# Parameter columns and step numbers spread over partitions by TensorE, output matrices loaded third and multiplied early, in a bidirectional Mamba2 and mixture-of-experts kernel

## The edit

The columns (128 x 16) are loaded as 32 rows of 64 numbers, and four products with a selecting matrix (`sown`) put them on their 128 partitions in PSUM; ScalarE copies them out. The 8 step numbers are loaded once, on 8 partitions, instead of on all 128, and two products with `owned` spread them. VectorE's selection of the step numbers is gone. The output matrices are issued ahead of the gate matrices, their product ahead of `time_steps`, into bank 1 instead of bank 0. There are 8 dummy products at the start instead of 11, and 1 instead of 3 around the turned tiles.

```diff
-STAY_WARM = (1, 2)
-WARM = 11
+SPREAD = 4
+STAY_WARM = 1
+WARM = 8
...
-        few = cut(2 * D * NHD)
-        mine = cut(D * NHD)
+        packed, few = cut(SPREAD * NCOL), cut(1)
+        sown, owned = cut(SPREAD, P), cut(2, P)
...
-        mo_ps = (bank[0][:, L:L + C], bank[5][:, 0:C])
+        mo_ps = (bank[1][:, L:L + C], bank[5][:, 0:C])
+        params_ps, steps_ps = bank[3][:, 0:NCOL], bank[2][:, 0:2]
...
-            sp.dma_start(cols, cols_d).then_inc(cols_in, 16)
+            sp.dma_start(packed[0:P // SPREAD, :], cols_d.rearrange("(a b) c -> a (b c)", b=SPREAD)).then_inc(cols_in, 16)
             sp.dma_start(inw[:, 0, :], wc_d[:, 0, P:TAPS_AT]).then_inc(inw_in[0], 16)
             for d in range(D):
+                sp.dma_start(mo_sb[halves_of[d], :, :], mo_d[:, 2 * d:2 * d + 2, :]).then_inc(mo_in, 16)
+            for d in range(D):
                 sp.dma_start(z_w[halves_of[d], :], wc_d[halves_of[d], d, 0:P]).then_inc(z_in, 16)
             sp.dma_start(inw[:, 1, :], wc_d[:, 1, P:TAPS_AT]).then_inc(inw_in[1], 16)
-            for d in range(D):
-                sp.dma_start(mo_sb[halves_of[d], :, :], mo_d[:, 2 * d:2 * d + 2, :]).then_inc(mo_in, 16)
...
+            pool.wait_ge(sown_ready, 2)
+            part = sown[0:P // SPREAD, :, :]
+            pool.affine_select(part, part, [[1, SPREAD], [-1, P]], ALU.is_equal, 0.0, base=0, channel_multiplier=SPREAD).then_inc(sown_ready, 1)
+            part = owned[0:2 * D * NHD, :, :].rearrange("p k (d r h) -> p (k d) r h", d=D, h=NHD)
+            pool.affine_select(part, part, [[-NHD, 2 * D], [0, P // D // NHD], [-1, NHD]], ALU.is_equal, 0.0, base=0, channel_multiplier=1).then_inc(sown_ready, 1)
...
                     pool.wait_ge(wdt_ready, 1)
-                    pool.wait_ge(cols_in, 16)
+                    pool.wait_ge(cols_ready, 1)
...
-            act.dma_start(few, rows_d[:, ROW_DTB:ROW_OPB].partition_broadcast(P).rearrange("p a c -> p (a c)")).then_inc(steps_in, 16)
+            act.dma_start(few[0:2 * D * NHD, :], rows_d[:, ROW_DTB:ROW_OPB].rearrange("o e -> e o")).then_inc(steps_in, 16)
...
-            act.wait_ge(cols_in, 16)
+            act.wait_ge(cols_spread, 1)
+            act.activation(cols, params_ps, ACT.Copy).then_inc(cols_ready, 1)
+            act.wait_ge(cols_spread, 2)
+            act.activation(dt_col, steps_ps, ACT.Copy).then_inc(steps_ready, 1)
+            act.wait_ge(cols_ready, 1)
...
             act.wait_ge(mo_ready, 1)
+            act.wait_ge(dt_ready, 1)
...
-            dve.wait_ge(mine_ready, 1)
-            dve.wait_ge(steps_in, 16)
-            by_step = few.rearrange("p (k e) -> p k e", k=2)
-            dve.tensor_tensor(by_step, by_step, bc(mine, 1, 2), ALU.mult).then_inc(steps_ready, 1)
-            dve.wait_ge(steps_ready, 1)
-            dve.tensor_reduce(dt_col, by_step, X, ALU.add).then_inc(steps_ready, 1)
             normal(1)
-            dve.wait_ge(cols_in, 16)
+            dve.wait_ge(cols_ready, 1)
...
+            def columns_spread():
+                pe.wait_ge(sown_ready, 3)
+                pe.wait_ge(cols_in, 16)
+                for b in range(SPREAD):
+                    ins = pe.matmul(params_ps, sown[0:P // SPREAD, b, :], packed[0:P // SPREAD, b * NCOL:b * NCOL + NCOL],
+                                    start=b == 0, stop=b == SPREAD - 1)
+                ins.then_inc(cols_spread, 1)
+
+            def steps_spread():
+                pe.wait_ge(sown_ready, 4)
+                pe.wait_ge(steps_in, 16)
+                for k in range(2):
+                    ins = pe.matmul(steps_ps[:, k:k + 1], owned[0:2 * D * NHD, k, :], few[0:2 * D * NHD, :], start=True, stop=True)
+                ins.then_inc(cols_spread, 1)
+
             def turned(s):
-                pe.wait_ge(u_ready, s * JT + JT)
                 for j in range(JT):
+                    pe.wait_ge(u_ready, s * JT + j + 1)
                     ins = pe.transpose(uT_ps[s][:, j * P:j * P + P], u[:, s * JT + j, :], ident)
                 ins.then_inc(uT_ready, 1)
...
+            def outputs_joined():
+                pe.wait_ge(mo_in, D * 16)
+                for d in range(D):
+                    part = here[d][0]
+                    ins = pe.matmul(mo_ps[d], mo_sb[part, 0, :], mo_sb[part, 1, :], start=True, stop=True)
+                ins.then_inc(mo_ready, 1)
...
+            columns_spread()
+            steps_spread()
+            keep_warm(STAY_WARM)
             turned(0)
-            keep_warm(STAY_WARM[0])
             turned(1)
-            keep_warm(STAY_WARM[1])
+            outputs_joined()
             time_steps(0)
             time_steps(1)
             conv(0, 0, xb_ps[0][:, 0:L])
             conv(0, 1, xb_ps[0][:, L:2 * L]).then_inc(xb_ready, 1)
             gates(0)
             proj_c(0)
-            pe.wait_ge(rstack_ready, S + 1)
-            pe.wait_ge(mo_in, D * 16)
-            for d in range(D):
-                part = here[d][0]
-                ins = pe.matmul(mo_ps[d], mo_sb[part, 0, :], mo_sb[part, 1, :], start=True, stop=True)
-            ins.then_inc(mo_ready, 1)
```

More of the change, by code:

```diff
@@ L129, in cut @@
             return v
-        cols = cut(NCOL)
+        params = cut(NCOL + 2)
+        cols, dt_col = params[:, 0:NCOL], params[:, NCOL:NCOL + 2]
         rows = cut(NROW)
@@ L146, in bidirectional_mamba_moe @@
         c1, c2, shift = cut(BT), cut(BT), cut(BT)
-        dt_col = cut(2)
         minus_a = cut(2)
@@ L222, in bidirectional_mamba_moe @@
         w_in = [sem(f"w_in{i}") for i in range(NSTAGE)]
-        init_done, warm_ready, pads_ready, wp_ready, dtall_ready, mo_ready, mo_copied, gw_ready, y1_ready, eye_ready, pick_ready, wdt_ready, dechi_ready, mine_ready, steps_ready, less_ready = (
+        init_done, warm_ready, pads_ready, wp_ready, dtall_ready, mo_ready, mo_copied, gw_ready, y1_ready, eye_ready, pick_ready, wdt_ready, dechi_ready, sown_ready, cols_spread, cols_ready, steps_ready, less_ready = (
             sem(n) for n in ("init_done", "warm_ready", "pads_ready", "wp_ready", "dtall_ready", "mo_ready", "mo_copied", "gw_ready", "y1_ready",
-                             "eye_ready", "pick_ready", "wdt_ready", "dechi_ready", "mine_ready", "steps_ready", "less_ready"))
+                             "eye_ready", "pick_ready", "wdt_ready", "dechi_ready", "sown_ready", "cols_spread", "cols_ready", "steps_ready", "less_ready"))
         whi_ready, wlo_ready = sem("whi_ready"), sem("wlo_ready")
@@ L367, in _ @@
                     pool.wait_ge(wdt_ready, 1)
-                    pool.wait_ge(cols_in, 16)
+                    pool.wait_ge(cols_ready, 1)
                     pool.tensor_tensor(w_dt[:, NHD:W_DT].rearrange("p (r q) -> p r q", r=2)[:, :, 0:NHD], bc(cols[:, WDT:WDT + NHD], 1, 2),
                                        bc(cols[:, WDT + NHD:WDT + 2 * NHD], 1, 2), ALU.add).then_inc(wdt_ready, 1)
-            pool.wait_ge(steps_ready, 2)
+            pool.wait_ge(steps_ready, 1)
             pool.tensor_tensor(minus_a[:, 0:1], euler, dt_col[:, 1:2], ALU.pow).then_inc(ea_ready, 1)
@@ L502, in _ @@
             act.wait_ge(dtT_ready, 1)
-            act.wait_ge(steps_ready, 2)
+            act.wait_ge(steps_ready, 1)
             act.activation(dtT, dtT_ps, ACT.Softplus, bias=dt_col[:, 0:1]).then_inc(dtT_kept, 1)
@@ L642, in _ @@
                 dve.memset(less[r * PICK:r * PICK + PICK, :], -1.0 if r % 2 else 0.0).then_inc(less_ready, 1)
-            dve.wait_ge(eye_ready, 2)
-            dve.tensor_reduce(mine.rearrange("p (d h) -> p d h", d=D), ident.rearrange("p (d r h) -> p d h r", d=D, h=NHD), X, ALU.add).then_inc(mine_ready, 1)
+            dve.memset(sown[0:P // SPREAD, :, :], 1.0).then_inc(sown_ready, 1)
+            dve.memset(owned[0:2 * D * NHD, :, :], 1.0).then_inc(sown_ready, 1)
             for s in range(S):
@@ L789, in _ @@
             dve.wait_ge(dt_ready, 1)
+            dve.wait_ge(mo_copied, D)
             dve.tensor_copy(dt_all, dt_ps.rearrange("p j (d k) -> p j d k", d=D)[:, :, :, 0:S * NHD]).then_inc(dtall_ready, 1)
```

## The program it belongs to

```python
x = x + attn(layernorm(x))          # x: [16, 256, 128]
x = x + ffn(layernorm(x))
# attn: rmsnorm, then the first 64 channels through one Mamba2 block, the last 64
# through another one in reverse time; each ends in y @ outp_w.T; both joined, @ op_w.T
def mamba2(u):                       # u: [b, l, 64]
    z, xBC, dt = split(u @ in_w.T)
    xBC = silu(causal_conv4(xBC, conv_w) + conv_b)
    dt = softplus(dt + dt_bias)      # 2 heads a direction
    A = -exp(A_log)
    h = exp(dt * A) * h + dt * x * B ; y = C . h + D * x     # scan over time
    return rmsnorm(y * silu(z), gnorm_w) @ outp_w.T
# ffn: 64 experts of width 88, 8 chosen by a grouped sigmoid router, and 2 shared ones
```

## Baseline

| | |
|---|---|
| time, median of 3 | 138.86 us (138.59 to 141.4) |
| the profiled execution's own time | 138.23 us |
| its span on the slowest core | 136.5 us |
| TensorE busy | 130.2 us, 95% |
| VectorE busy | 117.4 us, 86% |
| ScalarE, GpSimd busy | 94.8 and 94.7 us, 69% each |
| share of the chain that ended last | TensorE 80%, VectorE 11%, DMA 3% |
| 3.00 to 6.30 us: TensorE, DMA share, rate | 2.63 us busy, 0.71, 117 GB/s |
| 6.30 to 9.00 us: the same | 2.46 us busy, 0.93, 271 GB/s |
| 9.00 to 13.00 us: the same | 4.00 us busy, 0.95, 220 GB/s |

### One profiled run, no edit

The page is one execution under the profiler, slowest core; times in us unless marked ns, Lnnn a source line. Parts: engine busy times, 40 slices in busy tenths (PEclk is TensorE's granted clock), DMA queues, the critical chain, the costliest instruction groups (busy, mean ns, idle before and its releaser), DMA issues.

```text
span 136.5 us, 2557 instructions; the slowest of 8 cores (135.9 to 136.5 us)
## 1 busy us (share of the span) xinstructions
PE 130.2 (95%) x704; PEld 108.3 (79%) x704; DVE 117.4 (86%) x277; ACT 94.8 (69%) x202; POOL 94.7 (69%) x130
## 2 busy tenths in 40 slices
PE   7899999999998999999999999999999999999990
PEld 5566869778996998788888888888888888888870
DVE  1882997979678599999999999999999999998652
ACT  0489866384976967878967967877697687755630
POOL 4577574539779400099999879879978979975460
PEclk9999999999999999999999999999999999999999
DMA  4699840403734620004533312430441200000002
GB/s 82 146 281 198 253 125 7 115 0 82 158 111 115 164 71 0 0 2 115 115 115 115 113 28 96 115 97 20 115 115 26 95 0 0 0 2 5 2 0 77
DMA packets 6078, 11.19 MB, mean 82 GB/s; under 512 B 1200, under 2 KB 2992, under 8 KB 6064
## 3 DMA queue, kind: packets, MB, share of 16 engines
q1 hardware_dynamic: 5072, 9.97, 27.7%
q10 hardware_dynamic: 992, 1.05, 2.5%
HBM read 10.76 MB, written 0.26 MB: 81 GB/s over the span
## 4 chain that ended last, share of the span: by engine, by line
PE 80%; DVE 11%; DMA 3%; ACT 3%; issue 1%; POOL 1%; DVEq 0%; ACTq 0%
PE bank L1012 13%; PE bank L1014 12%; PE bank L1013 12%; PE bank L1275 8%; PE bank L1269 8%; PE bank L1270 8%; PE bank L1023 4%; PE bank L1024 4%; DMA arena<-in_x 3%; DVE arena L776 3%; PE bank L1115 2%; PE bank L1106 1%; PE bank L1051 1%; ACT L574 1%; PE bank L1036 1%; PE bank L1088 1%
## 5 line engine op out<-in xcount | busy, mean ns | idle before, releaser
L397 POOL TENSOR_TENSOR w_lo<-w_stage,w_hi 128x384 fp32r<-128x384 f32 (+1 forms) x46 | 47.8, 1049 | 11.8 <-ACT w_hi L478 10.9
L445 POOL TENSOR_TENSOR h_lo<-arena,h_hi 128x208 fp32r<-128x208 f32 (+1 forms) x45 | 33.3, 754 | 16.4 <-DVE arena L887 12.2
L1012 PE MATMUL bank<-x_hi,w_lo 128*128 128x512 f32 (+1 forms) x114 | 40.7, 357 | 0.5 <-ACT arena L553 0.2
L1013 PE MATMUL bank<-x_hi,w_hi 128*128 128x512 f32 (+1 forms) x114 | 39.4, 346 | 0.0
L1014 PE MATMUL bank<-x_lo,w_hi 128*128 128x512 f32 (+1 forms) x114 | 39.4, 346 | 0.0
L620 ACT ACTIVATE h_hi<-arena 128x512 fp32r<-128x512 f32 x46 | 28.4, 630 | 11.6 <-DVE arena L967 10.7
L967 DVE TENSOR_TENSOR arena<-arena,bank 128x512 f32<-128x512 f32 x44 | 28.9, 676 | 0.2
L946 DVE TENSOR_TENSOR h_lo<-arena,h_hi 128x304 fp32r<-128x304 f32 (+1 forms) x39 | 26.6, 704 | 0.7 <-ACT h_hi L620 0.7
L1012 PEld LDWEIGHTS bank<-x_hi,w_lo 128*128 128x128 f32 x114 | 21.5, 189 | 4.3 <-issue 1.3
L612 ACT ACTIVATE arena<-bank 128x512 f32<-128x512 f32 x34 | 20.1, 590 | 6.9 <-PE bank L1014 6.7
L901 DVE TENSOR_TENSOR arena<-bank,arena 128x512 f32<-128x512 f32 x34 | 23.0, 680 | 1.6 <-PE bank L1014 1.6
(11 more groups left out here) (156 smaller groups left out, 158.7 us busy)
## 6 DMA issues: line engine op xcount, KB each, us to landing
w_stage<-in_wall SPq DMA_DIRECT2D x22, 384.0 KB, 3.3
arena<-in_wc SPq DMA_DIRECT2D x2, 192.0 KB, 6.9
arena<-in_wc ACTq DMA_DIRECT2D x1, 384.0 KB, 7.4
arena<-in_wc ACTq DMA_DIRECT2D x1, 256.0 KB, 6.5
w_stage<-in_wall SPq DMA_DIRECT2D x1, 224.0 KB, 4.6
arena<-in_x SPq DMA_DIRECT2D x1, 128.0 KB, 2.9
arena<-in_x ACTq DMA_DIRECT2D x1, 128.0 KB, 3.9
arena<-in_wc ACTq DMA_DIRECT2D x1, 128.0 KB, 6.1
```

The lines of the kernel that those rows point to most:

```text
L397: pool.tensor_tensor(parts(w_lo[:, at], i), parts(staged(i), i), parts(w_hi[:, at].bitcast(F32), i), ALU.subtract).then_inc(wlo_ready, 1)
L445: pool.tensor_tensor(h_lo[q % NH][:, own], h[:, own], h_hi[q % NH][:, own].bitcast(F32), ALU.subtract).then_inc(lop_ready, 1)
L1012: pe.matmul(o, wk[1], hi, start=first, stop=False)
L1013: pe.matmul(o, wk[0], hi, start=False, stop=False)
```

## Forecast, written ahead of the run

The prediction took the first 13 us to be bound by a serial start, shifts reaching the end nearly one for one. Terms -0.05, -0.42, +0.5 and -0.45 gave -0.4 us, so 138.4 us, range 137.4 to 139.6 us.

## Timing with the edit

The kernel now needs 2.8% more time.

| | before | after |
|---|---|---|
| time, median | 138.77 us (6 runs) | 142.71 us (6 runs, 141.99 to 143.3) |
| ratio of after to before | | 1.0285, interval 1.0244 to 1.0326 |
| profiled execution's own time, span | 138.23, 136.5 us | 142.58, 140.7 us |
| spans of the eight cores | 135.9 to 136.5 us | 138.8 to 140.7 us |

The change makes the kernel 3.9 us slower. Ratios leave out executions more than 1.5% above the fastest of the same kernel, and those in which one die took over 1% longer than the other at a lower clock.

What follows compares the result with a forecast made beforehand.

Steps and rivals of the forecast that it cites:

- into the wait for the stacks, where today dummy products run: On TensorE's start: the output matrices' product leaves the dense stretch for this wait, gaining 0.42 us if the matrices have landed.
- Products and copy come before GpSimd's second power: At the start: columns land at 4.97 us at the latest, and their spreading is done before GpSimd's power, adding no delay.
- The strongest rival that the prediction named: At the start: queues gain nothing, matrices land near 9 us, late columns delay GpSimd's power 0.6 us; 140.3 us, no separate chance.
- The wait for the output matrices: Ahead of the step-size product: matrices land about 8.5 us, not before 8.04 us, so in-order TensorE is held about 0.5 us.
- -0.42 for the moved work: In the dense TensorE stretch: moving the output matrices' product out of it gains its 0.42 us.
- -0.45 for the lighter queues: In the load queues: some 210 fewer small packets bring later transfers 0.3 to 0.6 us forward, entered as -0.45 us.
- the two VectorE operations taken out: Step-number operations on VectorE, 0.18 + 0.16 us: removal gains only 0.05 us, as GpSimd's factor is ready only at 6.47 us.

## Looking back

### Why the prediction was wrong

It forecast 138.4 us, 0.4 us gained, in a range of 137.4 to 139.6 us; measured were 142.71 us, 3.9 us slower (ratio 1.0285, interval 1.0244 to 1.0326).

**The main cause, absent from the prediction: TensorE's clock.** After the change TensorE runs its step-size products and first convolutions at 1.2 instead of 2.4 GHz. On the slowest core the eight step-size passes took 1.90 us for 1.01 and four convolution pairs 3.70 us for 1.92; with gates and the product of the output matrices that is 3.16 of the 4.65 us by which the scan's first product came later. Part of the other 1.49 us is the clock as well: the column and step products took 2.65 us there (4.72 to 7.37 us), and 1.42 us on a core that had risen. The profile's granted clock reads 1.00 over these stretches on the slowest core; the half pace of the same shapes shows it. All eight cores ran the step sizes at half pace, none did before. The failed step is that the early product of the output matrices moves "into the wait for the stacks, where today dummy products run". It counted the dummies as free room, and did not ask what the products behind them would run at without them. The change cuts them from 14 to 9 and puts products of 16 columns and of one column in their time.

With only the dummies cut in the kernel before, the time rose by 1.0%, from 138.27 to 139.50 us. With them put back in the kernel after nothing was regained (ratio 1.0295): 26 of 32 cores still ended at 138.3 to 140.7 us, and 6, with the same program, at 136.7 to 137.2 us, which is what the clock costs. With GpSimd's second power also moved ahead, 4 of 32 cores were late, and the ratio was 1.0176 (interval 1.0075 to 1.0276). With dummies back, GpSimd's second power ahead of the addition that waits for the columns, and the output matrices at their old place, 46 of 48 cores ended at 136.1 to 137.6 us and the ratio was 1.0088. So fewer dummies are one part, and what stands between the dummies and the real work is the other. The small products alone do not do it: they are still in this last kernel, where 2 of 48 cores were late, against 3 of 64 and 1 of 56 in the kernel before on two chips. How the 2.0% divide among the three edits was not settled, since they act on the same clock, and which part of that stretch makes a core lose it stays open.

**"Products and copy come before GpSimd's second power": wrong.** On the slowest core the columns landed 3.1 us after their issue instead of 3.7, but the eight passes that spread them took from 4.72 to 6.6 us at the low clock, ScalarE copied them at 6.64 us, and the power ran at 7.12 instead of 5.74 us. The strongest rival that the prediction named had 0.6 us for this; it was 1.38 us. On a core that had risen, where the column products began at the same time, it ran at 6.27 us, so over half of the delay is the clock again. On TensorE the tiles are turned behind these products too. That remains when the clock is kept: with the dummies, the power and the output matrices put back and only the spreading left, the step-size passes start at 8.79 us on a core at full speed instead of 7.97, and the kernel is 1.2 us slower than before.

**The wait for the output matrices, counted as +0.5 us: right in kind, small in effect.** Expected at about 8.5 us and 0.5 us of wait; they landed at 9.48 us on the slowest core, with 0.51 us of idle TensorE. But the stacks came late as well: with the matrices put back to their old place the step sizes began at 9.32 us where they had begun at 10.26 us, still far behind 7.97 us, and the ratio, 1.0261, is within the interval of the change's own.

**"-0.42 for the moved work", the product of the output matrices: not gained.** The product left the dense stretch, and ran 0.80 us at the low clock right in front of the step sizes, on the chain.

**"-0.45 for the lighter queues": not shown, and off the chain.** Packets under 512 bytes in the first 20 us fell from 864 to 640. On the slowest core the second half of x could be read 0.38 us earlier (4.37 instead of 4.75 us). Over the eight cores it landed 3.3 us after its issue in the mean, for 3.55 us before; but with the old loads and only the dummies cut it was 3.2 us, so the lighter queues need not be the reason. The second normalisation then waited for GpSimd, so none of it arrived. That the two VectorE operations taken out would bring hardly anything was right, by the same power, now later.

The range ended at 139.6 us. It allowed for transfers and columns coming early or late and had no term for the clock, and 0.04 for a loss of over 2% was far too little.

### What to carry to other kernels

Dummy products ahead of and between the first real ones are not spare time: before cutting or displacing them, price every product that follows at half speed (here 0.43 against 0.85 us a pair), and read the pace of one repeated shape on each core, since one core of eight that loses its clock sets the time. A small parameter sent through TensorE and ScalarE saves packets, but it stands in the order of both engines ahead of the critical tiles, and every consumer in line waits with it. Where two waits end close together, taking one away shows the other.

### What the runs showed that was not expected

- The record of the granted clock can say 1.00 while TensorE works at half speed. On the slowest core after, every stretch from 4 to 18 us shows 1.00, yet convolution pairs follow at 0.85 us until 15.9 us and at 0.43 us after 17 us. Falls are recorded (core 0: 0.51, 0.50); a first rise that has not come is not, and the slowest core's mean of 1.000 hides it. The 1.00 of the kernel before hides it as well: on four of its cores all 11 early dummies took 5.06 us, the half pace of 8 in 3.78 us. The Trainium skill warns of this in "TensorE: Matmul & The Clock Gate", Seeing it yourself: such records have been seen to be unreliable. This trace agrees; the durations of one shape decide.
- Within one execution, cores with the same program differ by 1 to 4 us through the clock: in the kernel with three parts undone 136.5 to 137.3 us against 140.6 us, where the last early dummy ended at the same 6.07 us on two cores. On core 0 the clock rose during the eight column passes (1.29 us for them), on core 1 it did not (1.88 us) and stayed low until the convolutions, near 13.5 us.
- The clock can rise while TensorE is idle. With only the dummies cut in the kernel before, the slowest core ran all eight at half pace (3.78 us), then sat idle for 1.47 us, and its next two turning passes took 0.41 us, the full pace. The kernel before has little to spare: on its core 2 two turning passes at 5.86 us and the dummy behind them still ran at half pace, and the step sizes began at 7.50 us.
- The small products kept to a floor: the eight passes of 16 columns took 1.06 us at full speed, as much as eight step-size passes of 256 columns (1.08 us), and 1.89 us at half.
